# One level of Strassen's scheme in the projections and the FFN base of a fused attention and mixture-of-experts layer

### What does this kernel compute?

```python
xn = layernorm(x)
q, k, v = split(silu(xn @ qkv_w.T))            # 32 heads x (128, 128, 128)
p = where(n >= m, exp(-s_h * (n - m)), 0) * (q @ k.T)   # what the scan over blocks of 32 amounts to
a = p @ v
a = norm_w * a * rsqrt(mean(a * a over all heads) + 1e-5)
attn = (sigmoid(xn @ gate_w.T) * a) @ out_w.T
h = einsum('nd,erd->ner', xn, A)               # 8 experts, rank 16
hw = h * top2_of_softmax(xn @ W_router.T)
ffn = xn @ W_base.T + b_base + einsum('ner,eor->no', hw, B) * 2
out = x + attn + ffn                           # all in fp32
```

### What was edited?

- The hidden dimension and the output of a projection are each halved. A *unit* is a pair of weight matrices (k and q of a head, the gates of two heads, or v of four heads over half of the tokens of each batch) times both batches: a 2x2 by 2x2 block product. Its seven products (Strassen's scheme in Winograd's form, `product` m = 1 to 7) replace eight. Each is 2 x 3 matmuls of 512 columns, or 4 x 3 of 256 for v and the FFN base.
- Four heads an iteration: 8 units in each of 8 iterations.
- The token operands, seven combinations of x transposed, are made and split once, ahead of the loop. The weights' combinations are made by GpSimd for every unit.
- The four results of a unit are built up in three PSUM banks (p, q, r) and one SBUF tile (x). Products 2, 3, 4 and 7 accumulate into a bank that already holds a sum; three copies by ScalarE and three additions by VectorE per unit carry partial sums between banks. Silu, masks, gate and lows are computed in place in PSUM.
- Scores, attention and output are placed between the products of the units. Scores have three banks, the attention one and the output one.
- The router and the routing come before the loop, the FFN base is in the last two units of the last iteration. The decay tables of all heads go to DRAM at the start and are loaded per head; x plus the bias, and the routed hidden values, also pass through DRAM.

```diff
-GH = 2
-GROUPS = HEADS // GH
+SGS = HEADS // 4
+STEPS = 8
+UNITS = 8
+V1, V2, QK1, QK2, G23, QK3, QK0, G01 = range(UNITS)
+PRODUCT = {1: (0, 0), 2: (1, 1), 3: (6, 2), 4: (2, 6), 5: (3, 3), 6: (4, 4), 7: (5, 5)}
+BANK_OF = {1: "p", 2: "p", 3: "r", 4: "q", 5: "r", 6: "q", 7: "q"}
...
 # GpSimd, for every unit (the lows of the four pieces follow)
+pool.tensor_tensor(combo[:, 0, :], r[:, 2, :], r[:, 3, :], ALU.add).then_inc(combos, 1)
+pool.tensor_tensor(combo[:, 2, :], r[:, 0, :], r[:, 2, :], ALU.subtract).then_inc(combos, 1)
+pool.tensor_tensor(combo[:, 1, :], combo[:, 0, :], r[:, 0, :], ALU.subtract).then_inc(combos, 1)
+pool.tensor_tensor(combo[:, 3, :], r[:, 1, :], combo[:, 1, :], ALU.subtract).then_inc(combos, 1)
...
 # ScalarE, for every unit
+def copy_m1(i): wait m1_done, free["x"];      copy(xs[:], bp).then_inc(m1_copied, 1)
+def copy_u2(i): wait u2_made, c12_made;       copy(ys[:], bq).then_inc(u2_copied, 1)
+def copy_u3(i): wait m7_done;                 copy(xs[:], bq).then_inc(u3_copied, 1)
+def silu(i, c): act.activation(banks[c][:, cols], banks[c][:, cols], ACT.Silu).then_inc(silued[c], 1)
...
 # VectorE, for every unit
+def make_u2(i):  wait m6_done, m1_copied;  dve.tensor_tensor(bq, bq, xs[:], ALU.add).then_inc(u2_made, 1)
+def make_c22(i): wait m5_done, u3_copied;  dve.tensor_tensor(xs[:], br, xs[:], ALU.add).then_inc(c22_made, 1)
+def make_c12(i): wait m3_done, u2_copied;  dve.tensor_tensor(br, br, ys[:], ALU.add).then_inc(c12_made, 1)
+def lo(i, c):    wait high[c];  dve.tensor_tensor(part, banks[c][:, 0:n], of, ALU.subtract).then_inc(free[c], 1)
...
 # TensorE
+def product(g, i, m, by_token=False):
+    n = unit(g, i)
+    b = BANK_OF[m]
+    if m in (1, 5, 6):
+        at_least(pe, free[b], n)
+    else:
+        pe.wait_ge({7: u2_copied, 2: m1_copied, 4: u3_copied, 3: c22_made}[m], n + 1)
+    ...
+    for kc in range(2):
+        w = slice(kc * P, kc * P + P)
+        mm = three(banks[b], w_hi[i % 2][:, wi, w], w_lo[i % 2][:, wi, w], t_hi[:, ti, kc, :], t_lo[:, ti, kc, :],
+                   fresh and kc == 0, kc == 1)
+    mm.then_inc(m_done[m], 1)
...
+    prod(V1, 6, 1, 5)
+    scores(0)
+    prod(V1, 7, 2, 4, 3)
+    output(-4)
+    prod(V2, 1, 6)
+    output(-3)
+    prod(V2, 2, 7, 5, 4, 3)
+    attend(0)
+    prod(QK1, 1, 6)
+    output(-2)
+    scores(1)
+    prod(QK1, 2, 7, 5, 4, 3)
+    attend(1)
...
+    prod(G23, 1)
+    output(0)
+    prod(G23, 6, 2)
+    output(1)
+    attend(3)
+    prod(G23, 7)
+    output(2)
+    prod(G23, 5)
+    output(3)
+    prod(G23, 3, 4)
...
```

More of the change, by code:

```diff
@@ L95, in build @@
[L95 to L119, removed]
+        w_hi = [sb(f"w_hi{i}", [P, 7, 256], F32R) for i in range(2)]
+        w_lo = [sb(f"w_lo{i}", [P, 7, 256], F32R) for i in range(2)]
+        raw = [sb(f"raw{i}", [P, 4, 256]) for i in range(2)]
+        combo = sb("combo", [P, 4, 256])
+        xs = sb("xs", [P, SEQ])
@@ L150, in build @@
[L150 to L163, removed]
@@ L235, in weights @@
[L235 to L244, removed]
-        block = ctx.enter_context(nc.Block())
+        with ExitStack() as before:
+            t_raw = sb("t_raw", [P, 4, 2, SEQ], at=before)
+            x_t = sb("x_t", [P, KC, BATCH, SEQ], at=before)
+            ar = sb("ar", [P, KC, ER + EXPERTS], at=before)
+            h_keep = sb("h_keep", [P, NTB, ER + EXPERTS], at=before)
+            diff = sb("diff", [P, 2 * P], at=before)
+            sm = [None] + [sb(f"sm{i}", [P, NTB, EXPERTS], at=before) for i in range(1, 8)]
+            sm1 = [sb(f"sm1_{i}", [P, NTB], at=before) for i in range(7)]
+            near_b = sb("near_b", [P, HEADS - 8, 2 * P], at=before)
@@ new lines, in build @@
+        combos, wohi, wolo = sem("combos"), sem("wohi"), sem("wolo")
+        whi = {j: sem(f"whi{j}") for j in range(1, 5)}
+        wlo = {j: sem(f"wlo{j}") for j in range(1, 5)}
+        m_done = {m: sem(f"m{m}_done") for m in range(1, 8)}
+        m1_copied, u2_made, u2_copied, u3_copied = sem("m1_copied"), sem("u2_made"), sem("u2_copied"), sem("u3_copied")
+        c22_made, c12_made = sem("c22_made"), sem("c12_made")
+        silued = {c: sem(f"silued_{c}") for c in "pqrx"}
+        high = {c: sem(f"high_{c}") for c in "pqrx"}
@@ L256, in _ @@
                 if t == TB - 1:
[L257 to L265, removed]
-            sp.wait_ge(table_done, 3 * HEADS)
-            sp.dma_start(ar, a_router).then_inc(late_in, 16)
-            sp.dma_start(base_b, b_base.rearrange("(a h) -> a h", a=1).to_broadcast([P, HID])).then_inc(again_in, 16)
@@ new lines, in _ @@
+            body(0, first=True)
+            with sp.Fori(1, SGS - 1) as g:
+                body(g)
+            body(SGS - 1, final=True)
+            sp.wait_ge(xb_out, 32)
+            sp.wait_ge(hw_out, 16)
+            sp.dma_start(raw[0][:, :, :].rearrange("p a n -> p (a n)"), hw_dram).then_inc(raw_in[0], 16)
+            unit_taken(SGS - 1, G01)
+            sp.dma_start(raw[1][:, 0:2, :], w_chunks[FFN_B:FFN_B + 1].rearrange("a p (c n) -> (a p) c n", c=2)).then_inc(raw_in[1], 16)
+            for b in range(BATCH):
+                sp.wait_ge(s23, 2 * STEPS * SGS - 2 + 2 * b)
+                sp.dma_start(y[:, b * TB:(b + 1) * TB, :], xb_dram[:, b * TB:(b + 1) * TB, :]).then_inc(y_in[b], 16)
@@ new lines, in body, with combine, low, out_low @@
+            def body(g, first=False, final=False):
+                combine_, low_ = weights(g)
+                def combine(i):
+                    if not (final and i >= NEXT):
+                        combine_(i)
+                def low(i, j):
+                    if not (final and i >= NEXT):
+                        low_(i, j)
+                    elif j == 1 and i == NEXT + V1:
+                        pool.wait_ge(hwhi_done, 1)
+                        pool.tensor_tensor(hw_lo[:], raw[0][:, :, :].rearrange("p a n -> p (a n)"), hw_hi[:].bitcast(F32),
+                                           ALU.subtract).then_inc(hwlo_done, 1)
+                    elif j == 1:
+                        pool.wait_ge(bthi_done, 1)
+                        pool.tensor_tensor(bt_lo[:], raw[1][:, 0:2, :].rearrange("p a n -> p (a n)"), bt_hi[:].bitcast(F32),
+                                           ALU.subtract).then_inc(btlo_done, 1)
+                def out_low(k):
+                    pool.wait_ge(wohi, 2 * g + k + 1)
+                    pool.tensor_tensor(wo_lo[:, :, :].rearrange("p a n -> p (a n)"), raw[0][:, :, :].rearrange("p a n -> p (a n)"),
+                                       wo_hi[:, :, :].rearrange("p a n -> p (a n)").bitcast(F32), ALU.subtract).then_inc(wolo, 1)
+                def add_bias(b):
+                    pool.wait_ge(bias_in, 16)
+                    pool.wait_ge(xb_in[b], 16)
+                    part = acc[:, TB:, :]
+                    pool.tensor_tensor(part, part, base_b.unsqueeze(1).to_broadcast([P, TB, HID]), ALU.add).then_inc(xb_done, 1)
+                def add_square(s):
+                    if first and s < 0:
+                        return
+                    N = STEPS * g + s
+                    if first and s in (0, 2):
+                        add_bias(s // 2)
+                    pool.wait_ge(squared, N + 1)
+                    at_least(pool, summed, N)
+                    pool.tensor_tensor(sum_sq[:, s % 2, :], sum_sq[:, s % 2, :], square[:], ALU.add).then_inc(summed, 1)
+                low(V2, 3)
+                low(V2, 4)
+                combine(QK1)
+                low(QK1, 1)
+                low(QK2, 1)
+                low(QK1, 2)
+                low(QK1, 3)
+                add_square(0)
+                low(QK1, 4)
+                combine(QK2)
+                low(QK2, 3)
+                low(QK2, 2)
+                add_square(1)
+                low(QK2, 4)
+                low(G23, 1)
+                combine(G23)
+                low(G23, 3)
+                out_low(0)
+                low(G23, 2)
+                low(G23, 4)
+                add_square(2)
+                combine(QK3)
+                low(QK3, 1)
+                low(QK3, 3)
+                low(QK3, 2)
+                low(QK3, 4)
+                low(QK0, 1)
+                add_square(3)
+                combine(QK0)
+                low(QK0, 2)
+                low(QK0, 4)
+                low(QK0, 3)
+                combine(G01)
+                low(G01, 1)
+                low(G01, 2)
+                add_square(4)
+                low(G01, 4)
+                add_square(5)
+                low(G01, 3)
+                out_low(1)
+                add_square(6)
+                combine(NEXT + V1)
+                low(NEXT + V1, 1)
+                low(NEXT + V1, 3)
+                low(NEXT + V1, 2)
+                low(NEXT + V1, 4)
+                low(NEXT + V2, 1)
+                combine(NEXT + V2)
+                add_square(7)
+                low(NEXT + V2, 2)
+                if final:
+                    for b in range(BATCH):
```

(238 more changed lines are left out.)

1461 lines of the change are left out of this document (934 added, 527 removed).

### What did one profiled run look like?

How to read it: one execution, slowest core, us unless ns; L and a number is a source line. 1 busy time by engine, 2 the same in 40 slices (tenths; PEclk the granted TensorE clock), 3 DMA queues, 4 the chain that set the end, 5 groups by cost and what they waited for, 6 DMA issues and landing times.

```text
span 1201.3 us, 18952 instructions
## 1 busy us (share of the span) xinstructions
PE 1170.9 (97%) x6256; PEld 1013.1 (84%) x6256; DVE 716.2 (60%) x1216; ACT 523.2 (44%) x1076; POOL 343.4 (29%) x253
## 2 busy tenths in 40 slices
PE   5999999999999999999999999999999999999998
PEld 4888888888888888888888888888888888888887
DVE  6664655656565664655556465655656556465667
ACT  7543535434453543445344343543445354344520
POOL 3332313313231331323223131331323133132323
PEclk9999999999999999999999999999999999999999
DMA  4121101101011110201101010110111111020301
GB/s 159 36 53 36 53 18 44 44 17 52 27 43 35 33 54 18 52 17 44 44 22 54 29 52 17 44 44 17 52 35 40 30 36 51 17 52 25 106 1 70
DMA packets 27694, 50.31 MB, mean 42 GB/s; under 512 B 3232, under 2 KB 3232, under 8 KB 27680
## 3 DMA queue, kind: packets, MB, share of 16 engines
q1 hardware_dynamic: 27392, 50.10, 14.2%
q10 hardware_dynamic: 288, 0.03, 0.0%
HBM read 48.02 MB, written 2.10 MB: 42 GB/s over the span
## 4 chain that ended last, share of the span: by engine, by line
PE 83%; ACT 6%; DVE 5%; issue 5%; DMA 0%; ACTq 0%; POOL 0%; DVEq 0%; SPq 0%; POOLq 0%
PE proj L707 17%; PE proj L709 16%; PE proj L708 16%; PE outp L707 5%; PE outp L709 5%; PE outp L708 5%; PE score L709 3%; PE score L708 3%; PE score L707 3%; PE att L707 2%; PE att L709 2%; PE att L708 2%; DVE k_lo L583 2%; DVE gated L544 2%; PE score L779 2%
## 5 line engine op out<-in xcount | busy, mean ns | idle before, releaser
L707 PE MATMUL proj<-xhi,qkg_hi 128*128 128x512 f32 x768 | 303.5, 395 | 1.5 <-DVE xlo L525 1.5
L709 PE MATMUL proj<-xhi,qkg_lo 128*128 128x512 f32 x768 | 299.7, 390 | 0.0
L708 PE MATMUL proj<-xlo,qkg_hi 128*128 128x512 f32 x768 | 299.7, 390 | 0.0
L301 POOL TENSOR_TENSOR qkg_lo<-raw,qkg_hi 128x512 fp32r<-128x512 f32 x99 | 128.0, 1294 | 565.6 <-ACT qkg_hi L364 565.6
L462 ACT ACTIVATE p_hi<-pf 128x512 fp32r<-128x512 f32 (+2 forms) x192 | 86.6, 515 | 247.0 <-DVE pf L597 247.0
L709 PEld LDWEIGHTS proj<-xhi,qkg_lo 128*128 128x128 f32 x768 | 144.1, 188 | 31.5
L707 PEld LDWEIGHTS proj<-xhi,qkg_hi 128*128 128x128 f32 x768 | 144.4, 188 | 27.7 <-DVE xlo L525 1.8
L708 PEld LDWEIGHTS proj<-xlo,qkg_hi 128*128 128x128 f32 x768 | 144.5, 188 | 26.0
L555 DVE TENSOR_TENSOR acc<-acc,outp 128x512 f32<-128x512 f32 x128 | 88.1, 688 | 116.0 <-PE outp L709 116.0
L707 PE MATMUL proj<-wv_hi,xhi 128*128 128x256 f32 (+1 forms) x514 | 151.0, 294 | 4.1 <-ACT vf L437 2.6
L572 DVE TENSOR_TENSOR q_lo<-qf,q_hi 128x512 fp32r<-128x512 f32 x64 | 86.7, 1354 | 112.7 <-ACT q_hi L415 112.7
(11 more groups left out here) (193 smaller groups left out, 1978.2 us busy)
## 6 DMA issues: line engine op xcount, KB each, us to landing
raw<-w_chunks SPq DMA_DIRECT2D x165, 256.0 KB, 2.6
acc<-x SPq DMA_DIRECT2D x8, 256.0 KB, 5.9
decay<-x SPq DMA_DIRECT2D x1, 2048.0 KB, 10.6
out<-acc SPq DMA_DIRECT2D x8, 256.0 KB, 2.0
decay<-a_router SPq DMA_DIRECT2D x1, 272.0 KB, 3.0
decay<-b_base SPq DMA_DIRECT2D x1, 256.0 KB, 5.1
slope<-slopes ACTq DMA_DIRECT2D x1, 16.0 KB, 5.0
norm<-norm_w ACTq DMA_DIRECT2D x1, 16.0 KB, 5.5
```

What stands on the lines that cost most here:

```text
L301: pool.tensor_tensor(lo, raw[:, slot, :], hi.bitcast(F32), ALU.subtract).then_inc(wlo_done, 1)
L707: pe.matmul(out_, a_hi, b_hi, start=start, stop=False)
L708: pe.matmul(out_, a_hi, b_lo, start=False, stop=False)
L709: return pe.matmul(out_, a_lo, b_hi, start=False, stop=stop)
```

### What were the times without the change?

| | |
|---|---|
| median of 3 runs | 1202.82 us (1202.74 to 1204.02) |
| span of the profiled execution | 1201.3 us |
| TensorE busy (matmuls) | 1170.9 us, 97%, 6256 matmuls |
| VectorE busy | 716.2 us, 60% |
| ScalarE busy | 523.2 us, 44% |
| GpSimd busy | 343.4 us, 29% |
| chain of waits, share of TensorE | 83% |
| DMA | 50.31 MB, 42 GB/s over the span |

### What happened to the run time?

The edit saved 3.6% of the run time.

| | before | after |
|---|---|---|
| median | 1202.84 us (4 runs) | 1158.41 us (1157.16 to 1163.68, 4 runs) |
| ratio after to before | | 0.9635, 95% interval 0.9621 to 0.965 |
| span of the profiled execution | 1201.3 us | 1155.8 us |
| TensorE busy, matmuls | 1170.9 us, 6256 | 1090.5 us, 5848 |
| TensorE not busy | 30.4 us | 65.3 us |

The kernel is 3.65% faster, 44 us. The forecast was 1148 us (1118 to 1190).

What follows compares the result with a forecast made beforehand. The prediction took TensorE's matmuls to bound the kernel nearly everywhere. From 1202.8 us it took 90 saved, added 22 for the start and 14 for chain waits, giving 1149; it predicted 1148 us, range 1118 to 1190.

Steps and rivals of the forecast that it cites:

- That TensorE bounds the kernel and the time follows the number of matmuls: Nearly everywhere: TensorE busy 1009.9 of 1020 us, so time follows matmul count as long as the other engines keep up.
- 11.1 us saved per iteration, 88 in all: Projections of four heads: 36 fewer matmuls at 0.227 us and 24 at 0.12, over eight iterations.
- The intervals of the sum: Spacing of successive matmuls used to price the saving: 0.227 us for 512 columns, 0.12 for 256.
- 1 to 2% of waits on the chain over the banks, 14 us: Units: each hangs on a product, sum and copy chain of about 8 us; some waits remain in strict program order.
- 22 us more idle at the start: Before the loop: normalising all eight tiles, lows and differences on VectorE and the routing chain add about 22 us idle.
- At the end nothing much changes: End of the kernel: no notable change claimed, and no time added for it in the sum.
- The sum: Whole kernel: 1202.8 - 90 + 22 + 14 = 1149 us, with 1148 us predicted.
- The strongest way to the other side: Three PSUM banks for seven products: 64 units wait some 2 us each, 128 us, ending about 1260 us; slower given 0.09.

### Why was the prediction right, and where its terms were off?

The main cause of the outcome: TensorE's issue of matmuls bounds the loop before and after, and the change takes 60 of 480 projection matmuls per four heads away (36 of 512 columns, 24 of 256). With one product of each unit computed twice, eight products instead of seven, the kernel took 1251.7 us and not 1158.4, and an iteration 140.1 us and not 129.2. The gain of the loop, 105.6 us, arrived in full; 61.6 us of it were given back before, after and in the outermost iterations, beside work that only changed its place. The FFN base gave 1.6 us, and 45.5 us remained between the two profiled executions.

Point by point:

- **That TensorE bounds the kernel and the time follows the number of matmuls:** right. In a loop iteration TensorE is busy 129.2 of 129.2 us, with VectorE at 83 and ScalarE at 82 us; the prediction had estimated 85 and 92.
- **11.1 us saved per iteration, 88 in all:** right for the count, too small for the loop, which saved 13.2 us. With eight products again an iteration takes 140.1 us and four heads before took 142.4, so 2.3 us do not come from the count. Most of them are at v: by the starts in the timeline of one iteration, its 256-column matmuls followed each other every 0.129 us before and every 0.120 after, 24.9 us against 20.1, where the count alone gives 2.9. The two banks for projections were then used in turn, and the profile before showed short waits for the silu of v (2.6 us in the whole kernel) and for the low of k (7.0 us); the rest lies in gaps that the modelled ends of the matmuls hide, so their cause is argued and not shown. The intervals of the sum were taken from stretches without gaps.
- **1 to 2% of waits on the chain over the banks, 14 us:** this term failed. There are no such waits in the steady loop. With each of the three copies per unit lengthened by 0.19 us, the kernel took 1158.2 us and an iteration 129.1. The fillers between products were enough.
- **22 us more idle at the start:** the mis-sized term. The start lost 34 us beside the work that moved there, 27 of them idle time of TensorE, and the first iteration 10 more. The half clock that follows such idle time was not in the sum at all. The prediction counted the tokens' combinations and named the routing, but it priced each of VectorE's operations on 1024 elements at 1.35 us. Two early ones with both inputs in SBUF took 1.22 us each with GpSimd idle, and four later ones up to 3.4 us beside a subtraction on GpSimd; TensorE's waits between 37 and 45 us, where these stand, come to 4.1 us. It did not see ScalarE's exponentials and the table from DRAM as blocks in front of evacuations: with both out of the way, the kernel took 1151.4 us, 7.0 less. With the chain of small routing operations left out it took 1148.7 us, 9.7 less. In the first iteration TensorE is idle for 5.4 us, most of it while GpSimd's additions of the bias hold VectorE and the stores behind them delay the next weights; that is read from the trace and was not tried.
- **"At the end nothing much changes":** wrong. The last iteration lost 7 and the end 11 us. The load of x plus bias can only come once the queries and keys are dead, and VectorE waits 6.5 us for it; without that load the kernel took 1153.4 us, 5.1 less. At the very end one output bank is handed between TensorE and VectorE with no filler between (0.9 us of idle at each hand-over at the least).
- **The sum:** 2 us more saved per iteration and no waits in the loop are 32 us in favour of the kernel; 22 us more lost at the start and 18 more at the end are 40 us against it. So 1158 was measured where 1148 was forecast. That the total is nearer than its terms is luck: the errors had opposite signs.

The strongest way to the other side, some 2 us of waiting in each of 64 units, did not occur at all. With the exponentials, the late load and the routing chain dealt with at once the kernel took 1138.0 us, so 20.4 of the 61.6 us are accounted for by runs (the late load and the chain were left out, though the result needs both, so this is not all to be won). That TensorE starts 7.1 us later (20.3 and not 13.2 us), since all eight tiles are normalised first, is read from the traces and was not tried. Nor was the splitting of the token operands, or the adding and storing of x plus bias in the first iteration; how the remaining 34 us divide stays open.

### What carries over to other kernels?

When an engine is busy all of the time in a loop, fewer instructions on it can pay in full, as they did here, where the products that wait for an evacuation have independent ones in front of them. Price the loop by the distance of two marks an iteration apart and not by gap-free intervals, and then price what the new scheme needs before its first and after its last iteration by itself: here that took 62 of 106 us. In prologues look at what stands in an engine's queue ahead of the evacuation that TensorE waits for; constants, tables and small dependent chains belong where that engine is idle.

### What did the runs show of the hardware?

- **VectorE beside GpSimd.** Lows with both inputs in SBUF took 1.37 us for 512 elements before the change (median of 64, 0.68 at the least); with one input in PSUM they take 0.68 us after it, though GpSimd is busy 642 instead of 343 us. The median and range of duration of two such tiles, before and after:

```profile
L572 DVE TENSOR_TENSOR q_lo<-qf,q_hi x64: 684/1365/1368, 27.7 to 1138.9; 128x512 fp32r<-128x512 f32 x64
```
```profile
L979 DVE TENSOR_TENSOR q_lo<-bank_p,q_hi x32: 673/681/692, 54.2 to 1075.6; 128x512 fp32r<-128x512 f32 x32
...
L1266 DVE TENSOR_TENSOR t_lo<-t_raw,t_hi x4: 1212/2415/3395, 33.0 to 43.2; 128x1024 fp32r<-128x1024 f32 x4
L1266 DVE TENSOR_TENSOR t_lo<-x_t,t_hi x2: 1220/1222/1225, 25.7 to 26.8; 128x1024 fp32r<-128x1024 f32 x2
```

  The Trainium skill, "GPSIMD Engine Reference", section 1 (Specifications), says that GpSimd's SBUF interfaces are shared with VectorE and that they contend when a VectorE instruction runs in a 2-port mode or has two SBUF inputs. The trace agrees: 1.22 us alone, up to 3.40 us beside GpSimd. Computing in place in PSUM thus also saved VectorE time.
- **VectorE held until GpSimd ends.** A copy of four columns, with one SBUF input, took 0.17 us when it began just ahead of a GpSimd addition. Where the addition had begun first, the copy ended with it, after 1.24 us in the loop and after 4.35 us beside an addition of 4.79 us:

```profile
1017.52 0.17 DVE L1042 COPY norm_now<-half_norm 128x4 f32<-128x4 f32 x1
1017.56 1.30 POOL L434 TENSOR_TENSOR sum_sq<-sum_sq,square 128x512 f32<-128x512 f32 x1 [0.47 <-ACT square L667]
...
242.39 1.29 POOL L434 TENSOR_TENSOR sum_sq<-sum_sq,square 128x512 f32<-128x512 f32 x1 [0.47 <-ACT square L667]
242.47 1.24 DVE L1042 COPY norm_now<-half_norm 128x4 f32 x1 [0.27 <-ACT square L667]
```

  So a large operation of GpSimd is a risk to VectorE's queue whatever the size of what stands in it.
- **The clock.** During or right after waits of TensorE of 7.1, 4.8, 4.3 and 4.7 us the granted clock fell to 0.50 for stretches of 6.8 us, and during one of 3.8 us for 3.4 us (a wait of 2.9 us at 39.3 us was followed by none). At that clock matmuls of 512 columns followed each other every 0.42 instead of 0.23 us. In four such stretches of the changed kernel TensorE was busy 18.7 us, and so lost about 9, an estimate; with three shorter ones it is 24.5 us and about 12. The Trainium skill, "TensorE: Matmul & The Clock Gate", Part 1, describes two states of the clock, 1.2 and 2.4 GHz, with the slower one granted when the engine has been idle; the trace agrees with the two levels. The profile's clock stands at 1.00 at the start of both kernels, but the first matmuls do not bear it out. Eight transposes took this long in the kernel before, as its first work after 13.2 us of idle time and again in the full stream:

```profile
13.21 1.94 PE L716 MATMUL score<-ident,acc 128*128 128x128 f32 x8 [13.21 <-DVE acc L519]
...
29.78 1.04 PE L716 MATMUL score<-ident,acc 128*128 128x128 f32 x8
```

  The first followed each other every 0.22 us and the later ones every 0.11 us. So TensorE began at half rate in a stretch whose row says 1.00, and a clock of 1.00 ahead of the first matmuls is not to be relied on. After its start the kernel before had full clock up to its last matmuls. Taking away a wait did not always take its half clock away: without the late load the half clock only came later.
